# A fused attention and quantised linear layer: quantisation pieces moved a step, a value copy moved between layer-norm pieces, values of the last positions projected once

## The edit

The two positions of tile 4 of every batch are gathered once, 16 rows in all, normalised and projected in the prologue and the first batch ("e"), stored to device memory and loaded back two rows at a time, for each batch. Value tile 3 of the first half is copied by ScalarE instead of VectorE. The rounding goes to the end of step 4, the end of the quantisation to step 5, and the rest of the first layer norm of step 2 behind the value copy.

```diff
+END_FIRST = {0: [("e", 0), ("u0", 0), ("u0", 1)], 3: [("e", 1)]}
-END = {0: [("v0", 4)], 3: [("v1", 4)]}

 def on_scalar(what, t):
-    return what in ("u0", "v0", "v1") and t > 0 and (what, t) != ("v0", 3)
+    return what == "e" or what in ("u0", "v0", "v1") and t > 0
...
# sync engine: loads and stores
+            for b in range(B):
+                sp.dma_start(x_ends[NNULL * b:NNULL * b + NNULL, :], x[b, N - NNULL:N, :]).then_inc(ends_in, 16)
             sp.dma_start(w_in[:, 2, :], wkv[:, 1024:2048]).then_inc(weights_in[2], 16)
...
+            def store_ends(c, k):
+                n, bank = c.w("e", k)
+                sp.wait_ge(work_evacuated[bank], n + 1)
+                cols = slice(512 * k, 512 * k + 512)
+                sp.dma_start(v_ends.rearrange("b n d -> (b n) d")[:, cols], v_sb[0:ENDS, KT - 1, cols]) \
+                    .then_inc(v_ends_out[k], 16)
+
+            def load_ends(c, b, k):
+                sp.wait_ge(weighted, c.pair(0) + 4 if k == 0 else c.pair(0))
+                sp.wait_ge(v_ends_out[k], 16)
+                cols = slice(512 * k, 512 * k + 512)
+                sp.dma_start(v_sb[0:NNULL, KT - 1, cols], v_ends[bass.ds(b, 1), :, cols].rearrange("b n d -> (b n) d")) \
+                    .then_inc(v_ends_in[k], 16)
...
             def body(c):
+                if not c.first:
+                    load_ends(c, c.b, 1)
                 if not c.last:
                     sp.wait_ge(normed, c.b * 2 + 1)
                     sp.dma_start(x_in[:], one(x_t, c.b + 1)).then_inc(x_loaded, 16)
+                    if c.first:
+                        store_ends(c, 0)
+                        store_ends(c, 1)
+                    load_ends(c, c.b + 1, 0)
                 if not c.first:
                     sp.wait_ge(out_ready, c.b)
                     store(c.b - 1)
...
# TensorE
+            def end_values(c, k):
+                o = use_work(c, "e", k)
+                pe.wait_ge(ends_low, 1)
+                product(o[0:ENDS, :], [p[:] for p in endsT], [w[:, 512 * k:512 * k + 512] for w in w_v]) \
+                    .then_inc(filled(c, "e", k), 1)
...
             def weigh(c, u):
                 k = c.pair(u)
                 pe.wait_ge(masked, 2 * k + 2)
+                if c.first and u == 0:
+                    pe.wait_ge(ends_low, 1)
+                if u % 4 == 0 and not c.first:
+                    pe.wait_ge(v_ends_in[u // 4], c.b * 16)
...
# VectorE, prologue
                 evacuate_x(c, 0)
+                ends_statistics()
                 evacuate_x(c, 1)
                 low_weights(1, w_q)
+                ends_scale()
...
# VectorE: what was one function is two
-            def finish_x1(b, y=lambda t: y_sb[:, t, :]):
+            def scale_y(b, y=lambda t: y_sb[:, t, :]):
                 dve.wait_ge(frstd_ready, b * 3 + 1)
                 stepped(standardise(tmp, y, fmv, frstd, True))
+
+            def finish_x1(b):
                 dve.wait_ge(x1_loaded, b * 16 + 16)
                 settle()
                 stepped(dve.tensor_tensor(x1[:], tmp[:], x1[:], ALU.add))
...
# VectorE, body
                         if u == 2:
-                            finish_x1(c.b - 1)
+                            scale_y(c.b - 1)
...
                     if u == 5:
-                        quantise_round(width)
                         quantise_ties(width)
-                    if u == 6:
                         quantise_end(width, wd_ready if c.first else xd_ready)
                     evacuate(c, c.place(MIDDLE, u))
+                    if u == 2 and not c.first:
+                        finish_x1(c.b - 1)
                     evacuate(c, c.place(LATE, u))
-                    evacuate(c, c.place(END, u))
+                    evacuate(c, c.closing(u))
+                    if u == 4:
+                        quantise_round(width)
```

More of the change, by code:

```diff
@@ L66 @@
           7: [("v0", 0)]}
+END_FIRST = {0: [("e", 0), ("u0", 0), ("u0", 1)], 3: [("e", 1)]}
 LATE = {0: [("v0", 3)], 1: [("y", 1)], 2: [("v1", 1)], 3: [("v1", 3)], 4: [("xT", 1)], 6: [("f", 0)], 7: [("v0", 1)]}
-END = {0: [("v0", 4)], 3: [("v1", 4)]}
 def on_scalar(what, t):
-    return what in ("u0", "v0", "v1") and t > 0 and (what, t) != ("v0", 3)
+    return what == "e" or what in ("u0", "v0", "v1") and t > 0
 def slot(table, u, first, last):
     uses = table.get(u, [])
-    if first and u == 0 and table is END:
-        uses = uses + [("u0", 0), ("u0", 1)]
     if first:
@@ L112, in bank_uses @@
             c += [("kT", u + 2)]
-        a += slot(MIDDLE, u, first, last) + slot(END, u, first, last)
+        a += slot(MIDDLE, u, first, last) + (END_FIRST.get(u, []) if first else [])
         b += slot(LATE, u, first, last)
@@ L166, in place, with closing @@
         return slot(table, u, self.first, self.last)
+    def closing(self, u):
+        return END_FIRST.get(u, []) if self.first else []
     def ahead(self, v):
@@ L224, in layer @@
     maxima = nc.dram_tensor("maxima", (B * PAIRS, 2, N), F32, kind="Internal").ap()
+    v_ends = nc.dram_tensor("v_ends", (B, NNULL, H * DH), F32, kind="Internal").ap()
     with ExitStack() as ctx:
@@ L260, in layer @@
         xln, xn = sb("xln", [128, TT, DIM]), sb("xn", [128, TT, DIM])
-        xlnT = split("xlnT", [128, KCOLS])
+        xlnT = split("xlnT", [128, KEYS])
+        ENDS = B * NNULL
+        AT_ENDS = slice(128, 128 + ENDS)
+        x_ends = sb("x_ends", [ENDS, DIM])
+        end_stats, end_mv = sb("end_stats", [ENDS, 6]), sb("end_mv", [ENDS, 2])
+        end_var, end_ln, end_rstd = (sb(n, [ENDS, 1]) for n in ("end_var", "end_ln", "end_rstd"))
+        endsT = split("endsT", [128, ENDS])
         xnT = split("xnT", [128, N])
@@ L328, in layer @@
         qk_scaled = sem("qk_scaled")
+        ends_in, ends_var, ends_logged, ends_rooted = sem("ends_in"), sem("ends_var"), sem("ends_logged"), sem("ends_rooted")
+        ends_stats, ends_mean = sem("ends_stats"), sem("ends_mean")
+        ends_normed, ends_turned, ends_high, ends_low = sem("ends_normed"), sem("ends_turned"), sem("ends_high"), sem("ends_low")
+        v_ends_cleared, v_ends_out = sem("v_ends_cleared"), [sem(f"v_ends_out{k}") for k in range(2)]
+        v_ends_in = [sem(f"v_ends_in{k}") for k in range(2)]
         pool_waited, dve_waited = sem("pool_waited"), sem("dve_waited")
@@ L462, in _ @@
                 pool.memset(t[:, 0:NNULL].bitcast(F32), 0.0)
-                pool.memset(t[:, NNULL + N:].bitcast(F32), 0.0)
             pool.memset(ones_sb[:], 1.0).then_inc(cleared, 1)
+            pool.memset(v_sb[:, KT - 1, :], 0.0).then_inc(v_ends_cleared, 1)
             pool.wait_ge(weights_in[1], 16)
@@ L648, in evacuate_work @@
                         act.wait_ge(work_filled[bank], n + 1)
+                        if what == "e":
+                            act.wait_ge(v_ends_cleared, 1)
+                            act.activation(v_sb[0:ENDS, KT - 1, 512 * t:512 * t + 512], ps_work[0:ENDS, bank, :], ACT.Copy) \
+                                .then_inc(work_evacuated[bank], 1)
+                            continue
                         act.activation(v_sb[:, t, cols], ps_work[:, bank, :], ACT.Copy).then_inc(work_evacuated[bank], 1)
@@ L663, in prologue @@
                 split_weights(1, w_q)
+                rstd_of(ends_var, 0, end_var, end_ln, ends_logged, end_rstd, ends_rooted)
                 squares(c, 5)
@@ L678, in prologue @@
                 split_weights(2, w_v)
+                act.wait_ge(ends_turned, 1)
+                act.activation(endsT[0][:], ps_heads[:, AT_ENDS], ACT.Copy).then_inc(ends_high, 1)
                 act.wait_ge(late_in, 16 * N_LATE)
@@ L702, in body @@
                     evacuate_work(c, c.place(LATE, u))
-                    evacuate_work(c, c.place(END, u))
+                    evacuate_work(c, c.closing(u))
                     if u in (0, 1) and not c.last:
@@ L906, in prologue @@
                 pe.wait_ge(consts_in, 16 * N_CONST)
+                pe.wait_ge(ends_normed, 1)
+                pe.transpose(ps_heads[:, AT_ENDS], x_ends[:], ident[0:ENDS, 0:ENDS]).then_inc(ends_turned, 1)
                 pe.wait_ge(null_ready, 1)
@@ L919, in fill @@
                         value_tile(c, what, t)
+                    if what == "e":
+                        end_values(c, t)
                     if what == "y":
@@ L964, in body @@
                     fill(c, c.place(LATE, u))
-                    fill(c, c.place(END, u))
+                    fill(c, c.closing(u))
                     if not (c.last and u == PAIRS - 1):
@@ L1116, in prep_xln, with ends_statistics, ends_scale, ends_split @@
                 layer_stats(lambda t: xln[:, t, :], stats, mv, var, var_ready)
+            def ends_statistics():
+                dve.wait_ge(ends_in, 16 * B)
+                dve.bn_stats(end_stats[:], x_ends[:]).then_inc(ends_stats, 1)
+                dve.wait_ge(ends_stats, 1)
+                dve.bn_aggr(end_mv[:], end_stats[:]).then_inc(ends_mean, 1)
```

(13 more changed lines are left out.)

## The computation

```python
x = x + layernorm(attention(layernorm(x)))
x = x + layernorm(linear(layernorm(x)))

# attention(x): b = 8, n = 512, h = 16, dh = 64, 2 null keys, j = 514
q = (layernorm(x) * g + b) @ Wq
k, v = split(x @ Wkv)
k, v = concat([null_k, k]), concat([null_v, v])
q, k = l2norm(q) * q_scale, l2norm(k) * k_scale
sim = q @ k.T * 8 + slopes * -abs(jcol - irow)
out = softmax(where(causal, -big, sim)) @ v @ Wout

# linear(x): blocks of 32 features share a scale, values are rounded to the fp6 e2m3 grid
scales = max(max(abs(block)) / 7.5, 1e-30)
xd = nearest_on_grid(block / scales) * scales   # ties to the lower value
out = xd @ wd.T + bias                          # wd: the weight, quantised in the same way
```

## Baseline

| what | value |
|---|---|
| median of 3 runs | 808.53 us (807.69 to 813.25) |
| the profiled execution | 809.39 us, span 807.8 us |
| TensorE (PE) busy | 742.1 us, 92% of the span |
| VectorE (DVE) busy | 544.4 us, 67% |
| ScalarE (ACT) busy | 468.1 us, 58% |
| GpSimd (POOL) busy | 452.0 us, 56% |
| chain that ended last | PE 69%, DVE 16%, ACT 5%, issue 5%, POOL 2% |
| granted TensorE clock, mean | 0.978 of full speed |

### Profiler output for the unedited kernel

The page is one execution under the profiler, slowest core; times in us unless marked ns, Lnnn a source line. Parts: engine busy times, 40 slices in busy tenths (PEclk is TensorE's granted clock), DMA queues, the critical chain, the costliest instruction groups (busy, mean ns, idle before and its releaser), DMA issues.

```text
span 807.8 us, 20032 instructions
## 1 busy us (share of the span) xinstructions
PE 742.1 (92%) x6579; PEld 547.2 (68%) x6579; DVE 544.4 (67%) x1057; ACT 468.1 (58%) x808; POOL 452.0 (56%) x1174
## 2 busy tenths in 40 slices
PE   4599999998999989999899989999899998999883
PEld 3477766766776766767667667867677676676663
DVE  5754745778658785678767686587756777557537
ACT  4556746466646756567564666467564575646520
POOL 4146756367545575457664576365754476636840
PEclk9889989999999999999999999999999999999996
DMA  8300000000100001000010001000010000100000
GB/s 182 60 14 2 1 2 2 1 2 2 41 0 0 0 0 40 0 0 0 1 39 0 0 0 40 0 0 0 0 40 0 0 0 0 28 1 2 1 27 14
DMA packets 16086, 11.05 MB, mean 14 GB/s; under 512 B 1486, under 2 KB 15310, under 8 KB 15940
## 3 DMA queue, kind: packets, MB, share of 16 engines
q1 hardware_dynamic: 15382, 8.66, 4.2%
q0 software_dynamic: 640, 1.69, 1.2%
HBM read 8.26 MB, written 2.10 MB: 13 GB/s over the span
## 4 chain that ended last, share of the span: by engine, by line
PE 69%; DVE 16%; ACT 5%; issue 5%; POOL 2%; SPq 1%; DMA 1%; DVEq 0%; ACTq 0%; POOLq 0%
PE ps_scores L819 19%; PE ps_heads L834 12%; PE ps_work L857 10%; PE ps_work L872 7%; PE ps_work L765 6%; PE ps_work L766 5%; PE ps_work L767 5%; PE ps_work L846 4%; DVE tmp L1104 2%; ACT k_hi L620 2%; PE ps_work L844 2%; DVE qn L1164 2%; ACT r_s L605 1%; DVE kn L1164 1%; ACT v_sb L649 1%
## 5 line engine op out<-in xcount | busy, mean ns | idle before, releaser
L486 POOL TENSOR_SCALAR_AFFINE_SELECT probs<-probs 128x128 f32<-128x128 f32 (+1 forms) x512 | 132.2, 295 | 273.7 <-ACT probs L582 269.0
L582 ACT ACTIVATE probs<-ps_scores 128x1024 f32<-128x1024 f32 (+2 forms) x192 | 170.0, 886 | 81.9 <-PE ps_scores L819 81.3
L510 POOL TENSOR_TENSOR added<-added,probs 128x258 f32<-128x258 f32 (+2 forms) x384 | 165.3, 437 | 20.0
L834 PE MATMUL ps_heads<-probs,v_sb 128*64 128x512 f32 (+4 forms) x1280 | 156.9, 389 | 2.4 <-POOL probs L486 2.4
L834 PEld LDWEIGHTS ps_heads<-probs,v_sb 128*64 128x64 f32 x1280 | 82.0, 136 | 82.8 <-issue 69.9
L500 POOL TENSOR_TENSOR added<-probs 128x386 f32<-128x386 f32 x128 | 117.3, 937 | 0.0
L605 ACT ACTIVATE r_s<-ps_work 128x512 f32<-128x512 f32 x64 | 38.3, 599 | 123.1 <-PE ps_work L846 123.0
L1147 DVE TENSOR_REDUCE ss<-sq 128x16 f32<-128x1024 f32 x64 | 77.9, 1218 | 41.0 <-ACT sq L594 41.0
L819 PE MATMUL ps_scores<-q_hi,k_hi 64*128 64x512 f32 (+4 forms) x640 | 105.4, 325 | 0.0
L819 PE MATMUL ps_scores<-q_hi,k_lo 64*128 64x512 f32 (+4 forms) x640 | 94.1, 290 | 0.0
L819 PE MATMUL ps_scores<-q_lo,k_hi 64*128 64x512 f32 (+4 forms) x640 | 94.0, 290 | 0.0
(11 more groups left out here) (160 smaller groups left out, 1451.9 us busy)
## 6 DMA issues: line engine op xcount, KB each, us to landing
x_in<-in_L_attn_x_dram SPq DMA_DIRECT2D x8, 256.0 KB, 3.0
x<-in_L_attn_x_dram SPq DMA_DIRECT2D x8, 256.0 KB, 3.0
out_dram<-g_s SPq DMA_DIRECT2D x7, 256.0 KB, 2.4
heads<-in_L_attn_Wkv_dram SPq DMA_DIRECT2D x2, 512.0 KB, 5.6
k_rows<-in_krows_dram POOLq DMA_DIRECT2D x2, 493.9 KB, 12.1
heads<-in_L_attn_Wq_dram SPq DMA_DIRECT2D x1, 512.0 KB, 8.3
wout_sb<-in_L_attn_Wout_dram SPq DMA_DIRECT2D x1, 512.0 KB, 8.5
k_rows<-in_krows_dram POOLq DMA_DIRECT2D x2, 164.6 KB, 8.5
```

The costliest lines, as they stand in the source:

```text
L486: last = pool.affine_select(out=tk, in_=tk, compare_op=ALU.is_ge, fill=0.0, base=0, pattern=[[1, width]], channel_multiplier=-1)
L510: pool.tensor_tensor(a[:, at:], a[:, at:], p[:, PCOL[kt]:PCOL[kt] + QN[kt]], ALU.add) \
L582: act.activation(probs_sb[v % 2][:, :, p0:p0 + CW[j]], ps_scores[:, k % 4:k % 4 + 2, 0:CW[j]], ACT.Exp) \
L834: mm = pe.matmul(ps_heads[HALF[half], Q0[kt]:], v_sb[:, kt, h0:h0 + DH], probs[u % 2][half][:, PCOL[kt]:PCOL[kt] + QN[kt]], start=(kt == 0 ...
```

## Forecast, written ahead of the run

TensorE, busy 92% of the span, was taken as the bound. Per batch 2.3 - 0.6 + 1.2 + 1.0 = 3.9 us, seven times 27 us; after 2 us cost and a discount, 23 us off 808.5: 785 us, range 775 to 798.

## Measured

The edit saved 4.2% of the run time.

The changed kernel takes 775.41 us (median of 4 runs, 772.26 to 776.27) against 809.0 us for the kernel before in the same comparison: a ratio of 0.9582, 95% interval 0.9538 to 0.9626. The profiled execution took 774.71 us, with a span of 773.1 us.

The account below looks back on a forecast made before the run.

Parts of the forecast that it names:

- three sources of the gain: Per batch on TensorE: two value tiles gone 2.3 us, earlier value copy 1.2 us, quantisation ended a step sooner 1.0 us.
- Two value tiles fewer: Two value tiles per batch leave TensorE, each 0.24 us waiting for ScalarE's copy and 0.90 us until scores: saves 2.3 us.
- The next input comes late: Next input's load waits behind the last pair's weighting, statistics 3 to 4 us later, ScalarE's exponentials delayed: costs 0.6 us.
- The value copy between the layer-norm pieces: Third step: TensorE's 1.25 us wait for the copy behind VectorE's layer-norm block shrinks, saving about 1.2 us per batch.
- The quantisation pieces: Ending a step sooner removes TensorE's 1.63 us wait; rounding ahead of the query remainder costs some: net 1.0 us per batch.
- The first batch and the prologue: Eight small loads and a layer-norm of their own, estimated to cost 2 us.
- The discount: Allowance for slips of the stretch bound by VectorE; with it, 23 us were taken off.
- The strongest counter-case: Late input load and rounding before query remainder each stall TensorE some 3 us per batch: about 816 us; no chance given.

## Review

### Why the prediction was right, and where its sum was off

The forecast was 785 us, with a range of 775 to 798 us. The measured 775.41 us lies at the lower end of that range: 33.6 us were gained where 23 us had been taken off. That it lies inside, by 0.4 us, is in part luck: the four runs spread from 772.26 to 776.27 us. The direction and the three sources of the gain were right; the sum was too small.

The cause is that in each of seven rounds the matmuls of two value tiles left TensorE's path, and with them its waits for ScalarE's copies ahead of those tiles (0.24 and 0.25 us), for VectorE's value copy (1.25 us) and most of that for the last quantisation product (1.63 us); two new waits, 0.41 and 1.18 us, put back less. A round went from 93.89 to 89.85 us; its waits went from 3.77 to 1.82 us in all, and the rest is mostly the two tiles' matmuls. The length of a step runs here from its first 512-wide score matmul to that of the next, in batch 3. Each part, run alone, moved its own steps and, but for falls of the clock, no other: projecting the end values once took 794.13 us, the quantisation order 799.1 us and the moved value copy 794.47 us, against 809.49 us for the kernel before. These three gains sum to 40.8 us, 6.7 us more than the 34.1 us of all three together (809.49 - 775.41). By the step lengths at full clock they are about 13.6, 5.9 and 10.5 us, together 30.0 us, beside 29.8 us in the changed kernel (seven rounds and the first batch): the parts add up, and what is over stands in falls of the clock, which differ between executions.

- **Two value tiles fewer, forecast 2.3 us per batch.** They were read off as 0.24 us of waiting for ScalarE's copy plus 0.90 us of work, twice. Steps 0 and 3 became shorter by 1.24 and 1.21 us, 2.45 us together. Right.
- **The next input comes late, forecast to give back 0.6 us.** VectorE waited 3.47 us for it, inside the estimate of 3 to 4 us, and step 1 grew from 16.23 to 16.82 us. With the input's load issued ahead of the load that waits, step 1 was back at 16.23 us and the kernel took 769.66 us. Right in mechanism and size, but it counts six times and not seven: the last round loads no input. The changed kernel still pays it.
- **The value copy between the layer-norm pieces, forecast 1.2 us.** Step 2 went from 11.99 to 10.45 us: 1.54 us. TensorE's wait for the copy, 1.25 us, was taken as the whole; the key projection began 10.37 us into the step (349.50 - 339.13) and now begins at 8.87 us (334.96 - 326.09), which is 1.5 us. The rest is lost overlap: where a projection waits for nothing, it starts 0.41 us behind the start of the four transposes ahead of it (309.19 and 309.60 us in the trace before), while the trace counts them as running for 0.66 us and a wait only from their end. The term was undersized by about that.
- **The quantisation pieces, forecast a net 1.0 us.** Both sides were named. A new wait of 1.18 us for the query remainder made step 5 longer by 1.25 us. Step 6 became shorter by 1.88 us: the wait for the last product fell from 1.63 to 0.23 us (and then stood on the normalised queries), and, which no term had, step 6's own wait of 0.40 us for the query remainder went. The net was 0.63 us, oversized by 0.4 us. In a loop round the rounding's move is what makes it pay: with the rounding back in step 5 and only the end moved, steps 5 and 6 took 21.73 us again, at full clock, for TensorE then waited 1.80 us for the query remainder in step 6.
- **The first batch and the prologue, forecast to cost 2 us.** This is the step that failed. The first scores began at 30.26 us instead of 30.19 us, and step 6 of the first batch began 0.26 us late, so the eight loads and the extra layer norm were almost hidden. The prediction let the change act on seven of the eight rounds only, and so left out the quantisation of the weight in the first: its last product held TensorE for 1.83 us too, and moving it was worth 1.5 us (step 6 took 9.59 us, and 11.12 us in the changed kernel with the old order in this batch only).
- **The discount.** The terms came to 27 us less 2 us, and 23 us were taken off for slips in the stretch where VectorE is nearly full. No such slip appeared in the changed kernel: 4.04 us per round, seven times, is 28.3 us.
- **What no term held: the clock.** In the trace before, step 6 of the first batch ran at a mean granted clock of 0.76 of full speed: 1.00 up to the end of a wait of 1.83 us and 0.55 behind it, that is mostly at the lower of the two levels (1.2 GHz). This cost 14.11 - 11.12 = 3.0 us beside the same order at full clock. Another fall, in steps 2 and 3 of batch 6 behind a wait of 1.25 us, cost about 1.5 us (12.97 and 12.21 us against 11.99 and 11.71 us). The changed trace has no fall between its first 48 us and its last 25 us. Together, 28.3 + 1.5 + 3.0 + 1.5 = 34.3 us, beside a difference of the two spans of 34.7 us. The Trainium skill, "TensorE: Matmul & The Clock Gate", Part 1, "What's actually happening", says that the clock follows how busy the engine has been lately; the traces agree in so far as these two falls stand behind waits.

The strongest counter-case, 816 us by stalls of some 3 us per batch each from the late input load and from the rounding ahead of the query remainder, named the right two places and missed their size: they cost 0.59 and 1.25 us. VectorE was held up by 3.47 us for the input and by 2.2 us for the rounding (356.60 to 358.77); of that, TensorE waited for 0.41 and 1.18 us. That the clock is the reason for the 4.5 us beyond the steps is read from one trace of each kernel. The mean granted clock recorded for the changed kernel's four runs (0.979 to 0.986) and for seven runs of the kernel before (0.974 to 0.981) points the same way; where and how often it falls in those other executions stays open.

### What to carry to other kernels

When one engine works through a list in program order and another waits for single items of it, put the awaited item between the pieces of a long block as soon as its input is there: step 2 gained 1.5 us for no work removed. Moving work ahead costs something where what it is moved in front of is itself awaited: here the rounding cost 1.25 us in its new step and gave back 1.88 us in the next, and the last pieces moved without it gave nothing in a loop round. Look also at the queue that issues loads: one load that waits for a semaphore held up the next input behind it, and swapping the two took step 1 from 16.82 back to 16.23 us (the whole kernel from 775.41 to 769.66 us, of which some 1.6 us may be the clock).

### What the runs showed of the hardware that was not expected

The clock fell after some waits and not after others of the same length. With the rounding back in step 5, TensorE waited 1.80 us at the same place in batches 2 and 3; the clock was 0.88 of full speed over step 6 of the one (14.22 us) and full over that of the other (12.85 us). So equal waits can differ in price by 1.4 us, and by 3.0 us in the first batch (14.11 and 11.12 us behind a wait of 1.83 us). Why the clock fell behind one and not behind the other stays open. It also differed where no code did: in step 0 of the first batch the changed kernel took 17.85 us at a clock of 0.71 from 30 to 48 us, the kernel with the rounding moved back 14.21 us at 0.98 from 30 to 44 us. These 3.6 us are nearly the whole spread of the changed kernel's runs (4.0 us).

Operations of VectorE and of GpSimd change their length with what the other does beside them. In the kernel before, two of the three rounding operations took 1.24 us each; moved to step 4 they took 0.69 us each, beside masks. Timelines of the kernel before, VectorE's two slow rounding operations, then GpSimd's masks at the start of step 5 and its additions beside the rounding:

```profile
378.67 1.24 DVE L1218 SCALAR_TENSOR_TENSOR g_y<-g_h,g_s 128x512 f32<-128x512 f32 x1
379.95 1.24 DVE L1220 TENSOR_TENSOR g_s<-g_y,g_x 128x512 f32<-128x512 f32 x1
```

```profile
372.63 1.31 POOL L486 TENSOR_SCALAR_AFFINE_SELECT probs<-probs 128x128 f32<-128x128 f32 x6 [3.02 <-ACT probs L582]
...
378.07 2.58 POOL L500 TENSOR_TENSOR added<-probs 128x386 f32<-128x386 f32 x2
```

In the changed kernel it was the pieces left in step 5 that ran long. From its timeline of VectorE, and then of GpSimd:

```profile
364.14 1.24 DVE L1305 TENSOR_TENSOR g_s<-g_s,g_h 128x512 f32<-128x512 f32 x1
365.42 1.24 DVE L1312 SCALAR_TENSOR_TENSOR g_y<-g_s,g_y 128x512 f32<-128x512 f32 x1
```

```profile
356.84 2.57 POOL L524 TENSOR_SCALAR_AFFINE_SELECT probs<-probs 128x128 f32<-128x128 f32 x6 [3.04 <-ACT probs L620]
...
363.53 2.58 POOL L538 TENSOR_TENSOR added<-probs 128x386 f32<-128x386 f32 x2
```

The slow ones run beside GpSimd's additions of two tensors (378.07 to 380.65 us before, 363.53 to 366.11 us after). Beside the masks it was the masks that paid: the same six took 1.31 us before, 2.57 us with the rounding beside them, and 1.30 us again in the kernel with the rounding alone put back. The Trainium skill, "GPSIMD Engine Reference", section 1, "Specifications", under SBUF interfaces, says that these are shared with VectorE and contended when VectorE reads two inputs there; the 1.24 us beside 0.69 us for operations of that kind, and the masks' 2.57 us beside 1.31 us, agree with it.
